# One of the two transposes of a new context moves ahead of the first scores, on TensorE and on VectorE

## The edit

The functions for the transposed context take the index `c` of one transpose where they looped over both. TensorE now issues transpose 0 ahead of the first scores of the step and transpose 1 behind them. VectorE computes low half 0 ahead of the maximum over these first scores and low half 1 behind it. ScalarE's order stays: both roundings, then the exponentials. The bytes moved and the instructions are the same.

```diff
@@ -809,11 +809,10 @@
                 act.activation(xT16[:, HI_HALF, :, r, :], bank[:, 0:MC * SQ].rearrange("p (c q) -> p c q", c=MC), ACT.Copy,
                                scale=2.0 ** 10).then_inc(a_hi, 1)
 
-            def round_ctxT(slot):
-                for c in range(CC):
-                    bank = next_full()
-                    act.activation(ctxT16[:, slot, CC * HI_HALF + c, 0:SK], bank[:, 0:SK], ACT.Copy, scale=c_scale[:, 0:1])\
-                       .then_inc(a_hi, 1)
+            def round_ctxT(slot, c):
+                bank = next_full()
+                act.activation(ctxT16[:, slot, CC * HI_HALF + c, 0:SK], bank[:, 0:SK], ACT.Copy, scale=c_scale[:, 0:1])\
+                   .then_inc(a_hi, 1)
 
             def round_ctx(slot, batch):
                 act.wait_ge(ctx_coef, batch + 1)
@@ -912,7 +912,8 @@
                     round_x(found[0])
                 found = ctx_batch(s, l, 3)
                 if found:
-                    round_ctxT(found[0])
+                    for c in range(CC):
+                        round_ctxT(found[0], c)
                 if s.unit(l - 2):
                     exponential(0, 0, 2)
                     exponential(0, 1, 2)
@@ -1014,12 +1015,11 @@
                 dve.scalar_tensor_tensor(xT16[:, LO_HALF, :, r, :], bank[:, 0:MC * SQ].rearrange("p (c q) -> p c q", c=MC),
                                          2.0 ** 10, xT16[:, HI_HALF, :, r, :], ALU.mult, ALU.subtract).then_inc(a_drained, 1)
 
-            def rest_of_ctxT(slot):
-                for c in range(CC):
-                    bank = next_rounded()
-                    dve.scalar_tensor_tensor(ctxT16[:, slot, CC * LO_HALF + c, 0:SK], bank[:, 0:SK], c_scale[:, 0:1],
-                                             ctxT16[:, slot, CC * HI_HALF + c, 0:SK], ALU.mult, ALU.subtract)\
-                       .then_inc(a_drained, 1)
+            def rest_of_ctxT(slot, c):
+                bank = next_rounded()
+                dve.scalar_tensor_tensor(ctxT16[:, slot, CC * LO_HALF + c, 0:SK], bank[:, 0:SK], c_scale[:, 0:1],
+                                         ctxT16[:, slot, CC * HI_HALF + c, 0:SK], ALU.mult, ALU.subtract)\
+                   .then_inc(a_drained, 1)
 
             def ctx_top(batch):
                 dve.wait_ge(ctx_loaded, 32 * (batch + 1))
@@ -1162,6 +1163,9 @@
                     bank = next_use()
                     dve.tensor_tensor(logits[:, r, :], bank[0:SQ, 0:E], gate_bias[:], ALU.add).then_inc(a_drained, 1)
                     logit_use = lo_uses.count
+                fresh = ctx_batch(s, l, 3)
+                if fresh:
+                    rest_of_ctxT(fresh[0], 0)
                 if s.unit(l - 2):
 
                     dve.wait_ge(rq_ready, NG * p + (l - 2) % NG + 1 if l > 1 else NG * p)
@@ -1169,9 +1173,8 @@
                 found = x_batch(s, l)
                 if found:
                     rest_of_x(found[0])
-                found = ctx_batch(s, l, 3)
-                if found:
-                    rest_of_ctxT(found[0])
+                if fresh:
+                    rest_of_ctxT(fresh[0], 1)
                 if s.cur:
                     dve.wait_ge(rk_ready, n + 1)
                     dve.tensor_tensor(kn[:].rearrange("p t h d -> p (t h) d"),
@@ -1356,14 +1359,13 @@
                     last = transpose(bank[:, SQ * c:SQ * c + SQ], x_in[:, r, 128 * c:128 * c + 128], SQ)
                 last.then_inc(a_full, 1)
 
-            def transpose_ctx(batch):
+            def transpose_ctx(batch, c):
                 pe.wait_ge(ctx_loaded, 32 * (batch + 1))
-                for c in range(CC):
-                    bank = next_bank()
-                    for t in range(KT):
-                        last = transpose(bank[:, 128 * t:128 * t + KROWS[t]],
-                                         ctx_whole[0:KROWS[t], t, 128 * c:128 * c + 128], KROWS[t])
-                    last.then_inc(a_full, 1)
+                bank = next_bank()
+                for t in range(KT):
+                    last = transpose(bank[:, 128 * t:128 * t + KROWS[t]],
+                                     ctx_whole[0:KROWS[t], t, 128 * c:128 * c + 128], KROWS[t])
+                last.then_inc(a_full, 1)
 
             def queries(g, after):
                 for t in range(2):
@@ -1522,15 +1525,17 @@
                     for c in range(MC):
                         last = mm(bank[0:SQ, 0:E], xn2T[:, c, :], gwT[:, c, :], start=(c == 0), stop=(c == MC - 1))
                     last.then_inc(a_full, 1)
+                fresh = ctx_batch(s, l, 3)
+                if fresh:
+                    transpose_ctx(fresh[1], 0)
                 if s.unit(l - 2):
                     scores(0)
                 found = x_batch(s, l)
                 if found:
                     transpose_x(*found)
                     x_use[0] = lo_uses.count
-                found = ctx_batch(s, l, 3)
-                if found:
-                    transpose_ctx(found[1])
+                if fresh:
+                    transpose_ctx(fresh[1], 1)
                     ctx_use[0] = lo_uses.count
                 if s.unit(l - 3):
                     for c in range(CC):
```

More of the change, by code:

```diff
@@ L842, in _ @@
             round_ctx(0, 0)
-            round_ctxT(0)
+            for c in range(CC):
+                round_ctxT(0, c)
             for i in range(2 * NG):
@@ L1077, in _ @@
             ctx_coefs(0, 0)
-            rest_of_ctxT(0)
+            for c in range(CC):
+                rest_of_ctxT(0, c)
             rest_of_ctx(0, 0)
@@ L1390, in _ @@
             x_use = [lo_uses.count]
-            transpose_ctx(0)
+            for c in range(CC):
+                transpose_ctx(0, c)
             ctx_use = [lo_uses.count]
```

## What the kernel has to compute

```python
# x: (32, 100, 512)   ctx: (32, 361, 256)   H = 16 heads, D = 128
q = rmsnorm((layernorm(x) @ Wq).reshape(B, Sq, H, D), gq)
k = rmsnorm((ctx @ Wk).reshape(B, Skv, H, D), gk)
v = (ctx @ Wv).reshape(B, Skv, H, D)
attn = softmax(einsum('bqhd,bkhd->bhqk', q, k) / sqrt(D))
x = x + tanh(g_xattn) * (einsum('bhqk,bkhd->bqhd', attn, v).reshape(B, Sq, H * D) @ Wo)
# then a mixture of experts over layernorm(x): 32 experts, 4 for each row
x = x + tanh(g_ffn) * moe(layernorm(x))
```

## The kernel as it stood

| | |
|---|---|
| time, median of 3 (lowest to highest) | 3660.35 us (3657.8 to 3662.85) |
| the profiled execution: its time, its span | 3663.66 us, 3661.9 us |
| TensorE matmul busy | 3412.0 us, 93% of the span |
| VectorE / ScalarE / GpSimd busy | 1867.6 / 1588.6 / 1435.5 us |
| mean granted TensorE clock | 0.977 |
| TensorE matmul busy between 468 and 2400 us | 1894.3 of 1932 us |
| share of TensorE in the chain that ended last | 81% |

### Profiler output for the unedited kernel

The page is one execution under the profiler, slowest core; times in us unless marked ns, Lnnn a source line. Parts: engine busy times, 40 slices in busy tenths (PEclk is TensorE's granted clock), DMA queues, the critical chain, the costliest instruction groups (busy, mean ns, idle before and its releaser), DMA issues.

```text
span 3661.9 us, 65049 instructions
## 1 busy us (share of the span) xinstructions
PE 3412.0 (93%) x21016; PEld 2127.9 (58%) x21017; DVE 1867.6 (51%) x3576; ACT 1588.6 (43%) x3366; POOL 1435.5 (39%) x1336
## 2 busy tenths in 40 slices
PE   2699999999999999999999999999389999999998
PEld 1466766667666666666666666675254444444443
DVE  4756565565656656556565665655672222222222
ACT  2455555555555545555555555554002222222222
POOL 1234334344343434434344343433414444444444
PEclk9899999999999999999999999999679999999999
DMA  4000000000000000000000000000125565665431
GB/s 155 14 22 14 18 16 24 22 13 18 14 27 18 17 19 14 18 26 17 18 13 18 26 17 18 14 16 10 43 60 109 125 171 123 170 155 123 75 72 31
DMA packets 115773, 173.12 MB, mean 47 GB/s; under 512 B 18065, under 2 KB 66815, under 8 KB 115507
## 3 DMA queue, kind: packets, MB, share of 16 engines
q0 software_dynamic: 30000, 63.66, 9.2%
q1 hardware_dynamic: 79203, 93.41, 9.1%
q10 hardware_dynamic: 6304, 12.58, 0.9%
HBM read 129.61 MB, written 48.35 MB: 49 GB/s over the span
## 4 chain that ended last, share of the span: by engine, by line
PE 81%; DVE 6%; issue 3%; DMA 3%; POOL 2%; ACT 2%; SPq 0%; POOLq 0%; DVEq 0%; ACTq 0%
PE ps_k L1406 13%; PE ps_s L1601 11%; PE ps_a L1350 10%; PE ps_a L1458 9%; PE ps_a L1375 7%; PE ps_w L1436 7%; PE ps_s L1450 7%; PE ps_a L1549 4%; PE ps_k L1623 3%; PE ps_w L1623 3%; DMA out<-o_tile,scatter_now 2%; PE ps_a L1502 2%; PE ps_w L1570 2%; POOL rk L677 1%; ACT kn L892 1%
## 5 line engine op out<-in xcount | busy, mean ns | idle before, releaser
L664 POOL TENSOR_TENSOR probs<-probs,p_inv 100x722 f32<-100x722 f32 x256 | 355.1, 1391 | 751.2 <-DVE p_inv L1101 751.2
L1406 PE MATMUL ps_k<-wk_sb,ctxT 128*128 128x512 f16 x2304 | 584.8, 381 | 0.0
L858 ACT ACTIVATE probs<-ps_s,s_bias,rq 100x361 f32<-100x361 f32 x512 | 333.2, 654 | 394.5 <-DVE s_bias L1094 393.6
L1601 PE MATMUL ps_s<-w_ring,xT_tile 128*128 x1056 | 491.7, 608 | 0.0
L1458 PE MATMUL ps_a<-pT,ctx 128*128 128x400 f16 (+1 forms) x2304 | 412.2, 333 | 37.7 <-DVE ctxT L1020 37.7
L1436 PE MATMUL ps_w<-wo_sb,oT 128*100 128x512 f16 x1536 | 378.0, 383 | 1.2 <-DVE oT L1111 1.2
L755 POOL DMA_INDIRECT out<-o_tile,scatter_now x132 | 211.2, 1600 | 412.8 <-issue 283.3
L1105 DVE SCALAR_TENSOR_TENSOR pT<-ps_a,pT 128x400 f16<-128x400 f32 (+1 forms) x384 | 207.5, 568 | 316.5 <-ACT pT L868 316.4
L1450 PE MATMUL ps_s<-kT,qT 128*100 128x361 f32 x1024 | 357.3, 470 | 3.4 <-ACT probs L858 3.4
L1310 DVE TENSOR_SCALAR g_min<-ps_s 128x256 f32<-128x256 f32 x132 | 56.1, 425 | 594.4 <-PE ps_s L1601 594.4
L674 POOL TENSOR_SCALAR k_se<-k_ss,epsk 128x12 f32<-128x12 f32 x128 | 41.4, 324 | 790.8 <-DVE k_ss L1135 673.5
(11 more groups left out here) (212 smaller groups left out, 5250.5 us busy)
## 6 DMA issues: line engine op xcount, KB each, us to landing
w_ring<-in_L_ffn_w_gate SPq DMA_DIRECT2D x32, 512.0 KB, 4.5
w_ring<-in_L_ffn_w_up SPq DMA_DIRECT2D x32, 512.0 KB, 5.5
w_ring<-in_L_ffn_w_down SPq DMA_DIRECT2D x32, 512.0 KB, 6.6
ctx_whole<-in_ctx SPq DMA_DIRECT2D x32, 256.0 KB, 2.7
x_in<-in_x SPq DMA_DIRECT2D x32, 200.0 KB
x1xn<-in_x SPq DMA_DIRECT2D x32, 200.0 KB
out<-x1xn SPq DMA_DIRECT2D x32, 200.0 KB
xn_rows<-x1xn SPq DMA_DIRECT2D x32, 200.0 KB
```

The source lines that it names most:

```text
L664: pool.tensor_tensor(pr, pr, p_inv[:, parity, 2 * hp:2 * hp + 2].unsqueeze(2) .broadcast_to([SQ, 2, SK]), ALU.mult).then_inc(probs_ready, 1)
L858: act.activation(probs[:, (l - lag) % 2, h, :], ps_s[0:SQ, j, 0:SK], ACT.Exp, bias=s_bias[:, hp, j:j + 1], scale=rq[:, g, h, r:r + 1], acc ...
L1406: last = mm(ps_k[:, t, :], ctxT16[:, slot, CC * xp + c, 128 * t:128 * t + 128], wk16[:, l % NG, c, W_HALF[wp], :], start=(c == 0 and (xp, ...
L1601: last = mm(ps_gu[:, r, :], xT_tile[:, r, c, :], wr[:, ds(w + c * 2 * F, 2 * F)], start=False, stop=(c == MC - 1))
```

## Forecast, written ahead of the run

The prediction took TensorE to bound the attention phase, busy 1894.3 of 1932 us. Gains of 16 + 9 = 25 us, less 4 us for delays, gave 3639 us, between 3625 and 3655, with 0.83 for faster by over 0.2%.

## Timing with the edit

Faster: a run takes 0.73% less time than it did.

| | before | after |
|---|---|---|
| time, median (lowest to highest) | 3660.02 us (3657.8 to 3662.85) | 3634.16 us (3628.81 to 3636.07) |
| ratio to before, 95% interval | | 0.9927 (0.9909 to 0.9944) |
| the profiled execution: its time, its span | 3663.66, 3661.9 us | 3634.46, 3632.7 us |
| TensorE busy / mean granted clock | 3412.0 us / 0.977 | 3409.3 us / 0.978 |

What follows compares the result with a forecast made beforehand.

Steps and rivals of the forecast that it cites:

- The wait that bounds the gain: TensorE, ahead of the first mix: waits for VectorE's low half, 1.23 us each, 38 us over 31 batches, the most to gain.
- Low half 0 ahead of the maximum, in step 3: VectorE in step 3: low half 0 ends at 1083.1 and not 1084.15, gain 1.0 us, 16 times.
- The same in step 7: VectorE in step 7, after ScalarE drains queries: low half 0 ends near 1000.15, not 1000.87; gain 0.6 us, 15 times.
- 4 us taken off for late exponentials and for latency at the second mix: Attention steps: maximum and exponentials 0.6 to 0.9 us later, first mix drained late, semaphore latency at second mix; 4 us deducted.
- The counter-case: Later exponentials and probabilities hold up second scores and next transposes, 1.5 us in each of 31 steps; 3682 us; slower 0.05.

## Review

### Why the prediction was right

The forecast was 3639 us (3625 to 3655), the measured time 3634.16 us. In 31 steps of the attention phase (16 steps 3 and 15 steps 7 of its loop) a new context is transposed, through the same two PSUM banks that mix, the product of the probabilities with the context, fills next. The time went down because TensorE, the engine that bounds this phase, waited 37.7 us before the change and 9.4 us after it, in total, for VectorE's low half of the first transpose. Mix does not read that low half; it waits because the bank is free only when VectorE has read it. 28.3 us of idle time are gone there; the medians differ by 25.9 us, with an interval of 20 to 33 us.

- **The wait that bounds the gain.** The prediction read from the waits ahead of mix that this one stall, 1.23 us in each of 31 steps, is all that the change could give back, 38 us. The trace has 37.7 us, and nothing else of TensorE's waits moved by more than 2 us in the attention phase. Right.
- **Low half 0 ahead of the maximum, in step 3.** The prediction put the gain at 1.0 us: VectorE was free for the low half or for the maximum over the scores, and the maximum with its bias, which stood ahead, takes 1.04 us. Measured from the first score or transpose to the first matmul of the values, the step went from 7.87 to 6.84 us. Right.
- **The same in step 7.** Here ScalarE, which must round each transpose first, is busy with queries. The prediction gave 0.6 us: low half 0 comes 0.72 us earlier, less a little because the second mix would wait for low half 1. Measured 0.78 us (7.56 to 6.78). Low half 0 came when forecast, within 0.1 us, and the second mix lost nothing: both mixes together took 3.24 us, 3.23 before, as low half 1 ended 0.13 us ahead of the middle of these 3.24 us. This term was sized too small, by 15 x 0.18 = 2.7 us.
- **4 us taken off for late exponentials and for latency at the second mix.** The delay was there: the first scores came 0.3 us later in their step (0.4 forecast), the maximum 0.5 us in step 3 and 0.8 us in step 7 (0.6 to 0.9 forecast). It cost nothing. The second scores still waited 3.4 us in all, as before. This deduction was the second step that missed, so that 21 us were forecast where the steps gave 16 x 1.03 + 15 x 0.78 = 28.2 us.
- **The counter-case, a slower kernel because the exponentials come too late.** It names a real mechanism, but there was enough slack: in a step 3 after the change the last exponential ended 0.71 us ahead of the second scores, which wait for it. With both low halves ahead of the maximum, the maximum came 1.0 us later relative to the mix, the second scores started 0.34 us later, a step 3 took 7.28 us and not 6.84, and the kernel 3646.09 us, 12 us more than with the change by the medians. So the slack does not cover a second low half, and putting that one behind the maximum is what keeps the change inside it.

Both moves are needed. With only TensorE's transpose ahead, and VectorE in its old order, the kernel took 3666.52 us, 0.16% slower than before: the scores came later, the maximum still stood ahead of both low halves, and the wait grew to 43.7 us. With only VectorE's low half ahead and both transposes still behind the scores it took 3650.38 us, and 30.0 us of the wait stayed: VectorE then waited for ScalarE, and ScalarE for TensorE. The two effects on the time, +6 and -9.5 us by the ratios, don't add up to the -27 us of both: low half 0 comes early only if its transpose is early and the maximum does not stand ahead of it.

And one transpose ahead is better than two. With both ahead of the scores and both low halves ahead of the maximum the kernel took 3665.99 us, more than before the change. The second transpose writes to the PSUM bank that another engine is still draining. With the scores between the two transposes, as in the change, TensorE works while the bank is drained, and waited 1.6 us, in one place; without them it waited 29.0 us in all for the drains of the queries and of their sums. The waits account for 18 of the 32 us that this kernel takes more than the change (29.0 less 1.6, less the 9.4 us ahead of mix, which are gone), and nine drops of TensorE's clock for some 13. The Trainium skill, page "Perfetto Trace Analysis", section "Matmuls", advises that independent matmul groups rotate through PSUM banks, so that one is emptied under the next group's matmuls. The traces agree on the purpose and show that rotation alone does not reach it: both kernels rotate through the same two banks, and the work between two uses makes the difference between 29.0 and 1.6 us.

### What to carry to other kernels

When the bound engine waits for the end of a chain over three engines (here transpose, rounding and low half, which frees a bank), see on which engines the first links stand behind other work, and move them ahead on all of these, not on one: here one move alone lost 6 us or won 9.5 us, and both won 27 us, by the ratios. Move only the part that the bound engine waits for first, and leave the rest behind the work that another chain waits for (the maximum), as long as the run time of what comes first, 1.6 us of mix here, covers it; it did, with 0.13 us to spare. Work that stands between two uses of a small ring of PSUM banks also hides their drains, so look at who still drains the bank before moving two uses next to each other.

### What the runs showed of the hardware

With both transposes ahead of the scores TensorE stood idle for 1.05 us in a step 3, in a phase in which it is otherwise busy nearly all the time, and in nine of the 15 steps 3 behind 300 us the granted clock went from 1.00 to its lower level, 1.2 GHz. In the one looked at closely it was 1.00 until 929.90 us and 0.67 in the mean of the next 1.90 us, in which the idle stretch lies; four score matmuls took 2.53 us in place of 1.38, and the step 9.01 us in place of 7.57. Ten such drops stand in the clock record between 300 and 2500 us, against one before and one after the change, and the mean granted clock was 0.972 to 0.975 in the ten runs of this kernel against 0.976 to 0.981 in the 27 of the kernel before. Before the change TensorE idled 1.35 us ahead of the mix in its step 3, longer in one piece, and the clock held in all 15. In the kernel with both transposes ahead TensorE came to the idle stretch from the matmuls of the query sums and three transposes; before the change it had also worked on the scores in between. Whether that is the reason was not tried. The Trainium skill, page "TensorE: Matmul & The Clock Gate", section "A second HAM failure mode: psum-queue depth-cycling", describes a kernel whose clock moves between its two levels because TensorE pauses shortly and often while it cycles through PSUM banks. This trace agrees in so far as the pauses are waits for a bank and drops come with them, which cost some 13 us in all. It does not show that the pauses suffice: the kernel before waits for a bank in these steps too, for 1.1 to 1.4 us each, and the one drop in its record between 300 and 2500 us lies at none of these waits.
